# Who halves the normalised x, where the value sums stand, and who splits the first transposed x

## The diff under test

For batches 3 to 7 `xn_half` is written by ScalarE from `xn`, directly behind the rounding of `xn`, in place of GpSimd from the rounded copy. In the odd batches TensorE's `value_sums` move from ahead of `gram_times_k` to behind the last part of the queries, and VectorE's `keep_sums` moves behind `rest_of_gk`. The rest of the first transposed x is written half by VectorE, half by GpSimd. In the stage behind the attention VectorE's order changes in three places (logits 3, the projection, `scale_y`).

```diff
@@ -599,6 +599,7 @@
                 alone(sp)
                 sp.dma_start(xT[:, u], xt_v[:, ds(b * KD, KD), :]).then_inc(xT_loaded[u], 16)
 
+            sp.wait_ge(half_step, 3)
             load_xT(2, 0)
             load_xT(3, 1)
             with sp.Fori(2, PAIRS) as it:
@@ -713,10 +714,7 @@
 
         @block.gpsimd
         def _(pool):
-            def halve_xn(b):
-                pool.wait_ge(xn_hi, b + 1)
-                nc.gpsimd.tensor_scalar(xn_half[:, :, 0:D], xn_r[:, 0, :, 0:D].bitcast(F32), 0.5, 1.0, ALU.mult, ALU.mult)\
-                    .then_inc(xn_halved, 1)
+
 
             def norm_x(b):
 
@@ -743,6 +741,9 @@
                                         ALU.add, ALU.mult).then_inc(x_mean_kept, 1)
 
             keep_stats(0)
+            pool.wait_ge(xT_hi, 1)
+            nc.gpsimd.tensor_tensor(xT_r[:, 1, 1], xT[:, 0, 1], xT_r[:, 0, 1].bitcast(F32), ALU.subtract)\
+                .then_inc(xT_split, 1)
             keep_stats(1)
             for k in range(KD):
                 pool.wait_ge(wout_summed, k + 1)
@@ -756,7 +757,6 @@
             for b in range(3, B):
                 keep_stats(b)
                 norm_x(b)
-                halve_xn(b)
                 rest_of_xT(b)
 
             def normalise_dispatch(b, m):
@@ -933,6 +933,8 @@
 
                 if begin == 0:
                     pe.wait_ge(xT_split, b + 1)
+                    if is_batch(b, 0):
+                        pe.wait_ge(half_step, 3)
                     pe.wait_ge(wqkv_split, 1)
                     if h == 0:
                         if is_batch(b, 1):
@@ -1019,8 +1021,6 @@
                     queries(b, odd, it, 0, 3)
                     transpose_norms(b - 1, first_back)
                     queries(b, odd, it, 1, end=3)
-                    if odd:
-                        value_sums(b)
                 else:
                     queries(b, odd, it, 0)
                 gram_times_k(b)
@@ -1028,6 +1028,8 @@
                     for h in range(KD):
                         spread_norms(b - 1, h)
                     queries(b, odd, it, 1, 3)
+                    if odd:
+                        value_sums(b)
                 else:
                     queries(b, odd, it, 1)
                     value_sums(b)
@@ -1395,6 +1397,10 @@
                 sc.wait_ge(xn_ready, b + 1)
                 sc.wait_ge(gram_in_psum, b)
                 act_fn(xn_r[:, 0, :, 0:D], xn[:], ACT.Copy).then_inc(xn_hi, 1)
+
+            def halve_xn(b):
+                if symmetric(b):
+                    act_fn(xn_half[:, :, 0:D], xn[:], ACT.Copy, scale=0.5).then_inc(xn_halved, 1)
 
             def round_second():
                 half = NT // 2
@@ -1602,6 +1608,7 @@
                     round_yT(0, first=True, at=0)
                 if following and back:
                     round_xn(b + 1)
+                    halve_xn(b + 1)
                     keep_qT(b, 1, False)
                 if end and back:
                     square_x2(b - 2, 1, NT)
@@ -2228,18 +2235,20 @@
                                        scalar=vb[:, int(odd), h:h + 1], in1=oT_r[:, 0, h, :].bitcast(F32),
                                        op0=ALU.add, op1=ALU.subtract).then_inc(oT_split, 1)
 
-            def keep_proj(b, first):
-                dve.wait_ge(proj_in_psum, b + 1)
-                if first:
-                    dve.wait_ge(bout_centred, 1)
-                else:
-                    dve.wait_ge(x2_stored, 16 * b)
-                    dve.wait_ge(x2_squared, b * NT)
-                for c in range(NT // 2):
+            def keep_proj(b, first, begin=0, end=NT // 2):
+                if begin == 0:
+                    dve.wait_ge(proj_in_psum, b + 1)
+                    if first:
+                        dve.wait_ge(bout_centred, 1)
+                    else:
+                        dve.wait_ge(x2_stored, 16 * b)
+                        dve.wait_ge(x2_squared, b * NT)
+                for c in range(begin, end):
                     last = v.tensor_tensor(proj[:, 2 * c:2 * c + 2, :],
                                            bank[6 + c][:, :].rearrange("p (t d) -> p t d", t=2),
                                            bout_bc[:].unsqueeze(1).to_broadcast([P, 2, D]), ALU.add)
-                last.then_inc(proj_ready, 1)
+                if end == NT // 2:
+                    last.then_inc(proj_ready, 1)
 
             def add_proj(b, begin=0, end=NT):
 
@@ -2266,7 +2275,9 @@
                 if is_batch(b, 1):
                     rest_of_xT(b, odd)
                 if front and not back:
-                    rest_of_xT(0, False)
+                    dve.wait_ge(xT_hi, 1)
+                    v.tensor_tensor(xT_r[:, 1, 0], xT[:, 0, 0], xT_r[:, 0, 0].bitcast(F32), ALU.subtract)\
+                        .then_inc(half_step, 1)
                     rest_of_wqkv(0)
                     rest_of_wqkv(1)
                     rest_of_gram(0)
@@ -2301,8 +2312,6 @@
                     norm_x(b + 1, 0, NT // 2)
                 if end:
                     add_proj(b - 2, 2, 3)
-                if odd:
-                    keep_sums(b, it)
                 if following and back and not symmetric(b + 1):
                     norm_x(b + 1, NT // 2, NT)
                 if end:
@@ -2317,6 +2326,8 @@
                     norm_x(b + 1, 0, NT // 2)
                 if front:
                     rest_of_gk(b)
+                if odd:
+                    keep_sums(b, it)
                 if before_y:
                     make_y(0, False)
                 if following and not back:
@@ -2462,9 +2473,9 @@
                 clamp_norm(b)
                 invert_norm(b)
                 keep_logits(0, 2, True)
+                keep_logits(0, 3, True)
                 for h in range(KD):
                     scale_o(b, h)
-                keep_logits(0, 3, True)
                 for h in range(KD):
                     rest_of_oT(b, True, h)
                 keep_logits(0, 4, True)
@@ -2475,8 +2486,9 @@
                 keep_logits(0, 5, True)
                 invert_sum(0, 2)
                 invert_sum(0, 3)
-                keep_proj(b, False)
+                keep_proj(b, False, end=1)
                 rest_of_dispatch(0, 0)
+                keep_proj(b, False, begin=1)
                 invert_sum(0, 4)
                 keep_logits(0, 6, True)
                 rest_of_dispatch(0, 1)
@@ -2516,8 +2528,9 @@
                             rest_of_yT(b + 1, k)
                     for n in SECOND_SHIFT[m] if second else [m + 1] if m + 1 < E else []:
                         shift_combine(b - 1, n, second)
-                    if second and m == 3:
+                    if is_batch(b, 2) and m == 3:
                         scale_y(1, B // 2, B - 1)
+                        dve.wait_ge(y_scaled, 2)
                     if is_batch(b, 3) and m % 2:
                         add_proj(B - 1, m // 2, m // 2 + 1)
                     if is_batch(b, 5) and m == 4:
@@ -2532,7 +2545,6 @@
             last_back_and_first_weights()
             attention_finished(dve)
             weights_of(1, second=True)
-            dve.wait_ge(y_scaled, 2)
             for b in range(2, B - 2):
                 weights_of(b)
             dve.wait_ge(y_scaled, 3)
```

## The program it belongs to

```python
def _L0_attn_ref(x, w_qkv, w_out, b_out, norm_g, norm_b):
    ...
    qkv = jnp.einsum('bnm,om->bno', x, w_qkv)
    qkv = qkv.reshape(b, n, 3, h, d)
    q, k, v = [jnp.transpose(qkv[:, :, i], (0, 2, 1, 3)) for i in range(3)]
    dots = jnp.einsum('bhid,bhjd->bhij', q, k)
    norm = jnp.sqrt(jnp.sum(dots * dots, axis=-1, keepdims=True))
    attn = dots / jnp.maximum(norm, EPS) * norm_g + norm_b
    out = jnp.einsum('bhij,bhjd->bhid', attn, v)
    out = jnp.transpose(out, (0, 2, 1, 3)).reshape(b, n, dim)
    return jnp.einsum('bnm,om->bno', out, w_out) + b_out

def _L0_ffn_ref(x, ...):
    ...
    logits = jnp.einsum('bnd,esd->bnes', xn, sn)
    dispatch = jax.nn.softmax(logits, axis=1)
    combine = jax.nn.softmax(logits.reshape(b, n, e * s), axis=-1)
    slots = jnp.einsum('bnd,bnes->besd', xn, dispatch)
    h = jnp.einsum('besd,edh->besh', slots, w1) + b1[None, :, None, :]
    h = jax.nn.gelu(h, approximate=False)
    eo = jnp.einsum('besh,ehd->besd', h, w2) + b2[None, :, None, :]
    eo = eo.reshape(b, e * s, DIM)
    return jnp.einsum('bmd,bnm->bnd', eo, combine)

x = x + _layernorm(_L0_attn_ref(_layernorm(x), ...))
x = x + _layernorm(_L0_ffn_ref(_layernorm(x), ...))
```

## The kernel as it stood

| what | us |
|---|---|
| median of 3 runs | 806.91 (806.04 to 806.97) |
| profiled execution, its own time | 806.02 |
| its span in the trace | 803.9 |
| TensorE (PE) busy | 791.6 (98%) |
| VectorE (DVE) busy | 684.9 (85%) |
| ScalarE (ACT) busy | 641.6 (80%) |
| GpSimd (POOL) busy | 222.5 (28%) |

### Profiler output for the unedited kernel

One profiled execution on the slowest core, in us unless ns is written; L12 is line 12 of the kernel. 1 busy time (PEld: TensorE's weight loads), 2 busy tenths in 40 slices (PEclk: granted clock), 3 DMA queues, 4 the chain that ended last, 5 costly groups with the idle time before them and its releaser, 6 DMA issues.

```text
span 803.9 us, 16646 instructions
## 1 busy us (share of the span) xinstructions
PE 791.6 (98%) x5162; PEld 690.5 (86%) x5162; DVE 684.9 (85%) x1323; ACT 641.6 (80%) x1296; POOL 222.5 (28%) x258
## 2 busy tenths in 40 slices
PE   8999999999999999999999999999999999999997
PEld 7767877777878888878989999999999999999997
DVE  8888878999999899998768889888888898488776
ACT  5888887856877887688588888888898988777775
POOL 0356660422322344354211304041414131000000
PEclk9999999999999999999999999999999999999999
DMA  8322411112223432126003030202011020376893
GB/s 297 141 79 94 138 58 54 53 60 99 83 103 117 168 120 105 67 80 209 1 1 106 1 105 2 104 0 81 23 42 63 8 97 0 118 249 211 271 300 109
DMA packets 55013, 80.70 MB, mean 100 GB/s; under 512 B 3249, under 2 KB 33841, under 8 KB 54833
## 3 DMA queue, kind: packets, MB, share of 16 engines
q1 hardware_dynamic: 54960, 80.07, 29.4%
HBM read 54.89 MB, written 25.17 MB: 100 GB/s over the span
## 4 chain that ended last, share of the span: by engine, by line
PE 76%; DVE 3%; ACT 1%; issue 1%; DVEq 0%; ACTq 0%
PE bank L1221 23%; PE bank L1265 17%; PE bank L1330 11%; PE bank L1106 9%; PE bank L1080 9%; PE bank L1213 3%; PE bank L1090 3%; DVE run_min L2417 1%; PE bank L1070 1%; DVE disp_r L2437 1%; DVE comb L2426 1%; DVE neg_lt L2403 0%; PE bank L1126 0%; PE bank L1116 0%; ACT slots_eo L1660 0%
## 5 line engine op out<-in xcount | busy, mean ns | idle before, releaser
L1221 PEld LDWEIGHTS bank<-w_r,act_r 128*128 128x128 f32 x1536 | 199.3, 190 | 11.3 <-issue 1.2
L1221 PE MATMUL bank<-w_r,act_r 128*128 128x256 f32 x1536 | 202.7, 282 | 0.0
L1106 PE MATMUL bank<-disp_r,y_r 128*128 128x512 f32 x384 | 103.3, 406 | 0.7 <-DVE disp_r L2437 0.5
L1080 PE MATMUL bank<-yT_r,snT 128*128 128x512 f32 x384 | 100.2, 396 | 0.1
L2653 DVE TENSOR_TENSOR act_r<-act,act_r 128x512 fp32r<-128x512 f32 x112 | 84.1, 757 | 17.7 <-ACT act_r L1831 17.0
L1330 PE MATMUL bank<-eo_r,comb_r 128*128 128x258 f32 x768 | 92.1, 282 | 0.0
L1330 PEld LDWEIGHTS bank<-eo_r,comb_r 128*128 128x128 f32 x768 | 92.0, 189 | 0.0
L1265 PE MATMUL bank<-snT,w_op 128*128 128x512 f32 x336 | 87.7, 395 | 0.2 <-DVE act L2647 0.2
L1080 PEld LDWEIGHTS bank<-yT_r,snT 128*128 128x128 f32 x384 | 71.5, 188 | 17.5 <-issue 1.0
L1106 PEld LDWEIGHTS bank<-disp_r,y_r 128*128 128x128 f32 x384 | 67.7, 189 | 13.3 <-DVE disp_r L2437 1.1
L1831 ACT ACTIVATE act_r<-act 128x512 fp32r<-128x512 f32 x112 | 70.9, 633 | 10.1
(11 more groups left out here) (238 smaller groups left out, 1629.3 us busy)
## 6 DMA issues: line engine op xcount, KB each, us to landing
combine_scratch<-comb SPq DMA_DIRECT2D x64, 256.0 KB, 2.0
stage<-in_w SPq DMA_DIRECT2D x16, 1024.0 KB, 5.3
stage<-combine_scratch SPq DMA_DIRECT2D x4, 2048.0 KB, 9.2
snT<-combine_scratch SPq DMA_DIRECT2D x4, 2048.0 KB, 9.4
slots_eo<-in_x_t SPq DMA_DIRECT2D x8, 512.0 KB, 6.0
x_scratch<-stage SPq DMA_DIRECT2D x8, 512.0 KB, 3.2
x<-x_scratch SPq DMA_DIRECT2D x8, 512.0 KB, 4.2
x_d<-x_scratch SPq DMA_DIRECT2D x8, 512.0 KB, 9.8
```

The lines of the kernel that those rows point to most:

```text
L1080: last = pe.matmul(bank[m % 2][:, :], snT[:, i, k, m * S:(m + 1) * S], yT_r[:, j, k, :], start=(n == 0), stop=(n == len(steps) - 1))
L1106: last = pe.matmul(bank[4 + k][:, :], y_r[:, i, t, k * P:(k + 1) * P], disp_r[h][:, j, t, :], start=(n == 0), stop=(n == len(fill_steps) - 1))
L1221: done = pe.matmul(bank[BH + 2 * f + c // 2][:, (c % 2) * D:(c % 2 + 1) * D], act_r[:, tile, a, c * S:(c + 1) * S], w2_r[:, w, j, :], star ...
```

## Measured

The kernel now needs 0.61% more time.

The changed kernel took 811.09 us (median of 6 runs, 810.09 to 812.67), the kernel before, run beside it, 805.96 us (805.30 to 806.97). The ratio is 1.0061, with a 95% interval of 1.0050 to 1.0072: slower by 5.1 us. The forecast was 810.3 us, with a range from 807.6 to 812.3 us. The span of the profiled execution grew from 803.9 to 808.2 us, at a granted clock of 1.00 in both. The profiled execution of the changed kernel was the shortest of its six (810.09 us), so its trace holds 4.3 us of the 5.1 us.

The account below looks back on a forecast made before the run. The prediction took TensorE to bound the whole span, with a second ring almost as long in the attention. From 806.9 us, 4.5 - 0.5 - 0.4 - 0.2, about 3.4 us more, gave 810.3 us, range 807.6 to 812.3.

Parts of the forecast that it names:

- The main cause: ScalarE's attention stretch, batches 3 to 7: one more pass over 128x1024, 1.06 us each, costs 4.5 us in all.
- The path: In the attention: ScalarE's squares, VectorE's keep_proj and TensorE's heads_times_q move back by nearly the whole pass; slack about 0.1 us.
- that rounding down: Attention, batches 3 to 7: the 1.06 us pass after about 0.1 us slack, counted as 0.9 us a batch.
- GpSimd's 2.08 us: Attention, GpSimd's halving: the 2.08 us taken off it each time was not on the path.
- The rival of the forecast: Attention: the pass vanishes in ScalarE's idle time, giving 805.8 us; chances 0.09 faster, 0.14 within 0.2%.
- The value sums: Odd batches: they fill TensorE's gk_r waits but hold up keep_sums and ScalarE's output rounding; 0.5 us gain.
- The shared first split: Ahead of the first queries: gives back 0.4 us of the 0.5 us they waited for wqkv_r.
- The order behind the attention: Stage behind the attention: the reordering is worth perhaps 0.2 us of gain.
- The sum: Whole kernel: 4.5 - 0.5 - 0.4 - 0.2, about 3.4 us more.
- The three side terms: Gains set against the pass: value sums 0.5 us, first split 0.4 us, reordering behind the attention 0.2 us.

## Afterwards

### Why the prediction was right, and which of its terms were not

**The main cause was as forecast.** The halving of the normalised x on ScalarE makes the kernel slower. With that step alone moved, the kernel before went from 806.18 to 810.66 us (ratio 1.0054, 1.0037 to 1.0071); with that step alone given back to GpSimd, the changed kernel came down from 811.09 to 807.17 us. It was not a matter of the data: a pass over 128x1024 whose result nobody reads, at the same place in ScalarE's queue, cost as much (811.04 us).

**The path was as forecast.** TensorE is busy 98% of the span, so it looks like the only bound, but in the attention a ring of dependences is almost as long as TensorE's own work of a round: GpSimd normalises x, ScalarE rounds it, keeps the queries and squares the x2 of an earlier batch, VectorE's `keep_proj` waits for those squares because it overwrites what they read, and TensorE's `heads_times_q` waits for `keep_proj`. Before, `keep_proj` ended at 86.89 us and `heads_times_q` began at 87.03 us without a wait. The ring closes because GpSimd's next normalisation waits for VectorE's `gram_r` (3.16 us in that round), which comes from the transposes behind `heads_times_q`. After, TensorE waited there 0.57, 0.86, 1.01, 0.67 and 1.05 us, next to exactly the five batches whose copy is halved: 4.2 us, against 4.5 us forecast from a pass of 1.06 us and 0.1 us of slack, taken as 0.9 us five times. (Without that rounding down it would have been 4.8 us.) Each time `heads_times_q` began 0.10 to 0.15 us after `keep_proj` had ended. In the kernel with the halving moved alone the waits came to 4.6 us, and the stretch from the first to the last `heads_times_q` grew by 5.2 us (119.55 against 114.31). The pass itself took 1.04 us. The Trainium skill, ScalarE: Activation LUTs, § What ACT_TABLE_LOAD costs, gives an ACTIVATE with immediate scale and bias as 186 ns and 0.833 ns an element, an estimate of 1.04 us for 1,024 elements; the trace agrees.

**GpSimd's 2.08 us were off the path, as forecast.** It had finished halving at 85.19 us, before the matmul that reads the copy ran at 85.38 us. With GpSimd keeping its halving and ScalarE given a useless pass the kernel took 811.04 us, with GpSimd relieved of it 810.66 us: the 2.08 us bring at most 0.4 us, which is within the intervals of the two (1.0040 to 1.0080 and 1.0037 to 1.0071).

**ScalarE's 80% load is not the measure.** The same useless pass three steps later in its queue, behind the squares, cost 3.3 us instead of 4.9 us (809.48 and 811.04 against 806.18 us). It no longer held up `heads_times_q`; a good part of what remained came by way of the Gram matrix that ScalarE copies for TensorE's transposes: they waited 2.0 us for it in place of 0.5 us, 1.44 us of it at once. The rest of the 3.3 us was not traced to a cause. The rival of the forecast, that ScalarE's idle time would swallow the pass, was wrong for this reason: the idle time was ScalarE waiting for its neighbours in the same ring, and a wait inside a ring is no room.

**The value sums: a term too large.** The forecast was 0.5 us of gain from moving them behind the queries. The waits for `gk_r` did fall, from 2.1 us to 0.7 us. But the sums' bias then reached ScalarE later, and the projection waited 1.1 us for the outputs' parts in three rounds. In a kernel with neither the halving on ScalarE nor the shared split, the stretch with all rounds was 0.1 us shorter than before (114.20 against 114.31 us, one execution of each). The trade was seen, its size was not.

**The shared first split: the step that failed in sign.** The forecast was that splitting the first transposed x between VectorE and GpSimd gives back 0.4 of the 0.5 us that the first queries waited for `wqkv_r`. It took for granted that each engine would do its half at its own speed. The wait was 0.61 us instead of 0.46 us, although ScalarE could round the transposed x 0.5 us earlier (at 7.91 instead of 8.37 us): VectorE's half took 1.81 us, where the whole takes 1.22 us alone. From VectorE's first subtraction to the first queries it took 2.56 us with the split and 1.98 us before, so the split costs 0.6 us where 0.4 us of gain was forecast. Taking the shared split out of a kernel without the ScalarE pass brought it from 807.17 to 805.08 us, or from a ratio of 1.0007 to one of 0.9987. That is 1.6 us, of which the traces show these 0.6 us; where the rest comes from stays open.

**The order behind the attention: a term too small.** Forecast 0.2 us; from the last `heads_times_q` to the end every kernel with the new order took 0.8 to 0.9 us less (666.87 against 667.71 us). One of the waits for `disp_r` went and another halved (0.48 to 0.24 us). Which of the three moves brings it was not tried.

**The sum was too small, and the time came close partly by luck.** The three side terms were forecast at 1.1 us of gain. By the traces the changed kernel has 0.2 us of loss ahead of the first `heads_times_q` (0.6 us of the split, less an earlier landing), 4.9 us of loss between the first and the last, and 0.8 us of gain behind them, which is the 4.3 us of the two spans. By the medians the loss was 5.1 us, where 3.4 us was forecast. The absolute time of 810.3 us was only 0.8 us off because the forecast started from a median of three runs, 806.9 us, and six runs of the same kernel gave 805.96 us; that 0.9 us hid over half of the miss.

### What to carry to other kernels

Before giving work to an engine that is idle a fifth of the time, follow what stands behind the chosen place in its queue until it meets the bounding engine: if the two arrive within 0.1 us of each other, as here, expect nearly the whole pass to show, once a round. If a useless pass of the same length at the same place costs as much, the place is at fault and not the work. And sharing one elementwise operation between VectorE and GpSimd is only a gain if the timeline shows the two running side by side at their own speeds.

### What the runs showed of the hardware

VectorE and GpSimd did not subtract side by side. Both operations read two operands from on-chip memory (SBUF). When GpSimd began its half 0.04 us ahead (9.05 us, 1.30 us long), VectorE's half ended at 10.90 us: 0.55 us after GpSimd's end at 10.35 us, as if it had only begun to move then. When VectorE began first, it took 0.69 us, GpSimd's half took 1.76 us instead of 1.30 us (lengths on GpSimd are rough in a profile), and VectorE's next pair of subtractions was stretched from 1.83 to 2.89 us. The Trainium skill, SBUF — State Buffer, § Who interferes with whom, describes this: a VectorE instruction with two SBUF inputs contends with a GpSimd instruction that reads SBUF, the shared ports are an exclusive lock, and the order of issue decides which of the two is blocked. Both orders of these traces agree with it. Which engine went first turned on 0.04 us one way and 0.06 us the other, in two kernels with the same start code, and with it who was held up; the time from VectorE's first subtraction to the first queries was nearly the same in both orders (2.56 and 2.52 us) and longer than without the split (1.96 to 1.98 us).
